# A gated cross-attention and adapter kernel: half of the row-sum products of the second query tile replaced by GpSimd additions, y normalised on ScalarE, and TensorE's end part reordered

## The chip, the cores and the metric

The kernel runs on 1 core of one Trainium2 chip. The metric is device microseconds of one execution. TensorE multiplies, VectorE (DVE), ScalarE (ACT) and GpSimd (POOL) work elementwise, SyncE (SP) issues most DMAs. Each engine runs its own list of instructions in order and waits on semaphores for the others.

## The reference

For 8 batches of x (256 x 512) with a context (256 x 128):

```python
# cross-attention: 16 query heads of 32, 4 key heads, causal
q = rope(rms_norm(layernorm(x)) * q_norm_w); k = rope(rms_norm(ctx) * k_norm_w); v = ctx
scores = where(causal, q @ k.T * 32 ** -0.5, -1e30)
x = x + tanh(g_xattn) * (softmax(scores) @ v) @ w_out.T
# ffn: 64 adapters of rank 16, the 4 with the largest norm are used
y = layernorm(x)
vecs = einsum('arh,bsh->bsar', A, y); routes = top-4 one-hot of norm(vecs) / 4
v = einsum('bsa,bsar->bsr', routes, vecs)
delta = einsum('bsa,ajr,bsr->bsj', routes, B, v)
x = x + tanh(g_ffn) * (y @ W.T + bias + delta)
```

All of it is float32.

## The kernel before

The work is a software pipeline over batches. `run` (L329) calls each engine's `step(i, here, before)` for i = -1 to 8. In step i stage A is the attention of batch i with projection and y; stage F is the feed-forward part of batch i - 1; stage N prepares queries and keys of batch i + 1; X loads and takes statistics for batch i + 2. Steps 1 to 5 have all four (2 to 5 are one loop body), step 6 lacks X, step 7 has F and A, step 8 only F, step 0 only A, N and X. The 256 tokens of a batch are two tiles of 128 (t = 0, 1).

Weights and operands of the large products are split into a high and a low float32r part, and a product is the sum of high x high, high x low and low x high (`products`, L469).

**Attention.** `scores` (L486) gives VectorE the row maxima (`maxima_of`). `scores_T` (L612) computes transposed scores in 12 units; ScalarE takes their exponentials into `probs0` (tile 0) and `probs1` (tile 1, two key blocks; units 4 to 7 are the diagonal block, units 8 to 11 the first block, L840), and GpSimd zeroes what is above the diagonal in the 8 diagonal blocks (L1443). `attend(u)` (L638) has four parts: u = 0, 2 are the row sums of tile 0, 1 (`ones` times the exponentials) and u = 1, 3 are the exponentials times `values`. For tile 1 each runs over two key blocks and four key heads, 8 products, where four heads, each of 32 output partitions, go side by side. `inverse_sums` and `quotient` (L1170, L1184) make the attention output on VectorE, ScalarE rounds it to `o_hi` (L846), VectorE makes `o_lo` (L1192), and `project(t)` (L683) multiplies with w_out.

**The y chain.** `residual` (L1225), per tile: x1 from the projection, `bn_stats`, `bn_aggr`, variance plus epsilon into `r_rms`; GpSimd raises it to -0.5 (L1454); VectorE meanwhile does `spread_low` (half of `u_lo`), then normalises into `scratch` (L1247). TensorE transposes (`y_transposed`, L479), ScalarE rounds (`high_y`), VectorE takes the low part (`y_low`).

**Feed-forward.** `choose` (L1150) multiplies the adapter vectors by the spread routes and, in steps with A, adds them up on VectorE, so that `chosen_sum` (L655) is one product; in step 8 it is 8 products that follow the picks. ScalarE copies its result to `v_hi`, VectorE makes `u_hi` (`spread_v`, L1202), `v_lo` and `u_lo`. `delta_high(t)` (16 products) and `delta_low(t)` (8) add to the accumulator of tile t, `result` (L1256) writes x_out.

**Order.** TensorE's order is written out by hand in its step (L751 to L820), VectorE's in L1327 to L1384, ScalarE's in L926 to L982, GpSimd's in L1432 to L1461. PSUM has 8 banks; two are the accumulators, six are given out in turn by `_unit_order` (L47), and `take` (L448) waits for the reader of the unit that held the bank before. In SBUF `u_hi` lies on the first half of `probs1`, `q_hi` and `q_lo` on `vecs`.

**SP's queue.** After `low_queries` and `low_keys` SP copies queries and keys of the next batch by 24 DMAs into `q_stack` and `k_stack`, group by group (L428), for the next step's scores; the shift row follows later (L409). It waits for `k_lo_ready` and `q_lo_ready`.

TensorE's end part of a step (L799 to L820):

```python
attend(2); attend(3)          # A
chosen_sum()                  # F
project(0); project(1)
delta_high(0); delta_high(1)
y_transposed(0); delta_low(0)
y_transposed(1); delta_low(1)
```

## Time and profile before

| what | value |
|---|---|
| median of 3 runs | 456.59 us (456.06 to 456.78) |
| the profiled execution | 456.31 us, span 454.6 us |
| PE busy | 425.8 us, 94% of the span |
| DVE / ACT / POOL busy | 357.0 / 171.2 / 107.9 us |
| granted TensorE clock | 0.999 |
| DMA | 41.92 MB, mean 92 GB/s |

The span is what the trace covers; the execution's own time is 1.7 us longer. Rows give start and duration in us from the span's start; a group gives busy us and the mean ns of one instruction, and the idle time of the engine before it with what ended it. A float32 product (`ones`, `values`, `spread_sum`) shows as two instructions. Durations of pipelined instructions overlap: the distance between two starts is what one costs in a full stream.

### The profile page before, as it was taken

The numbers are of one execution on the slowest core, as the hardware profiler recorded it, in microseconds if no ns is written. First come the engines' busy times: TensorE is split into PE (matmuls) and PEld (weight loads), VectorE is DVE, ScalarE is ACT, GpSimd is POOL, SyncE is SP. The second block draws the span as 40 slices with busy tenths as digits, with TensorE's granted clock in tenths as the row PEclk, the third lists the DMA queues.
The fourth block names the chain that finished last, engine by engine and source line by source line (L and its number), as shares of the span: only waits on it lengthen the run. The fifth ranks groups of instructions, "written<-read, shape, count | busy, mean of one in ns | idle before, by whom it ended". The sixth has DMA issues, their size and how long they took to land.

```text
span 454.6 us, 8603 instructions
## 1 busy us (share of the span) xinstructions
PE 425.8 (94%) x2811; PEld 330.6 (73%) x2811; DVE 357.0 (79%) x1121; ACT 171.2 (38%) x311; POOL 107.9 (24%) x116
## 2 busy tenths in 40 slices
PE   0569999999999999999999999999999999899997
PEld 0354797488966898488966898478956898478875
DVE  4899998888988888888978888888968873784061
ACT  1469665701454133701454033701454023701320
...
DMA packets 23627, 41.92 MB, mean 92 GB/s; under 512 B 4177, under 2 KB 11441, under 8 KB 23601
## 3 DMA queue, kind: packets, MB, share of 16 engines
...
q14 instruction: 12, 0.09, 0.1%
...
## 4 chain that ended last, share of the span: by engine, by line
PE 87%; DVE 6%; DMA 3%; ACT 1%; issue 1%; POOL 0%; DVEq 0%
PE acc L472 38%; PE bank L472 19%; PE bank L651 9%; PE bank L495 6%; PE bank L618 4%; DMA x_next<-in_x 3%; PE bank L680 2%; PE bank L582 2%; PE bank L483 2%; PE bank L634 2%; ACT probs L844 1%; PE bank L669 1%; PE acc L696 1%; PE bank L663 1%; DVE probs L1125 1%
## 5 line engine op out<-in xcount | busy, mean ns | idle before, releaser
L1125 DVE CUSTOM_DVE_ANT_0 probs<-bank,const 128x128 f32<-128x128 f32 (+1 forms) x248 | 72.9, 353 | 11.8 <-PE bank L495 10.6
L844 ACT ACTIVATE probs<-bank 128x512 f32<-128x512 f32 x94 | 48.8, 612 | 30.3 <-PE bank L618 27.7
L1448 POOL TENSOR_SCALAR_AFFINE_SELECT probs<-probs 128x512 f32<-128x512 f32 x56 | 40.7, 760 | 68.5 <-ACT probs L844 68.5
L1454 POOL TENSOR_TENSOR r_rms<-r_rms,minus_half 128x1 f32<-128x1 f32 x16 | 21.5, 1346 | 139.4 <-DVE r_rms L1240 139.4
L862 ACT CAST yT_hi<-bank 128x512 fp32r<-128x512 f32 x16 | 9.4, 587 | 95.6 <-PE bank L483 95.6
L472 PE MATMUL acc<-w_b_hi,u_hi 128*128 128x512 f32 x128 | 34.3, 390 | 0.3 <-DVE u_hi L1204 0.3
L472 PE MATMUL acc<-w_b_lo,u_hi 128*128 128x512 f32 x128 | 34.2, 389 | 0.0
L1436 POOL TENSOR_TENSOR x_out<-x_res,gated_bias 128x1024 f32<-128x1024 f32 x8 | 19.2, 2396 | 61.5 <-DMA out<-x_out 41.2
L472 PE MATMUL acc<-w_b_hi,u_lo 128*128 128x512 f32 x128 | 33.3, 401 | 0.0
L495 PE MATMUL bank<-k_stack,q_stack 96*128 96x128 f32 (+1 forms) x224 | 30.5, 278 | 0.0
L495 PEld LDWEIGHTS bank<-k_stack,q_stack 96*128 96x128 f32 x224 | 28.2, 190 | 0.5
L472 PEld LDWEIGHTS acc<-w_b_hi,u_hi 128*128 128x128 f32 x128 | 24.0, 188 | 5.6 <-issue 0.7
L472 PEld LDWEIGHTS acc<-w_b_lo,u_hi 128*128 128x128 f32 x128 | 24.0, 188 | 5.0
L651 PE MATMUL bank<-probs,ones 128*32 128x512 f32 x192 | 23.9, 600 | 3.3 <-ACT probs L844 3.2
L472 PEld LDWEIGHTS acc<-w_b_hi,u_lo 128*128 128x128 f32 x128 | 23.0, 188 | 4.3
L618 PE MATMUL bank<-q_stack,k_stack 97*128 97x512 f32 x84 | 25.4, 410 | 0.0
L930 ACT ACTIVATE probs<-acc 128x512 f32<-128x512 f32 x16 | 9.6, 598 | 41.6 <-PE acc L472 41.5
L1156 DVE TENSOR_TENSOR vecs<-vecs,bank 128x512 f32<-128x512 f32 x32 | 19.9, 682 | 5.4 <-PE bank L634 5.4
L930 ACT ACTIVATE probs<-bank 128x512 f32<-128x512 f32 x16 | 9.6, 600 | 36.7 <-PE bank L472 36.7
L1133 DVE COPY norms<-bank 128x128 f32<-128x128 f32 x8 | 2.3, 292 | 26.6 <-PE bank L592 26.6
L651 PE MATMUL bank<-probs,values 128*32 128x512 f32 x184 | 22.6, 592 | 0.0
L1204 DVE TENSOR_TENSOR u_hi<-spread,v_hi 128x1024 fp32r<-128x1024 bf16 x16 | 18.8, 1219 | 2.6 <-ACT v_hi L978 2.6
...
## 6 DMA issues: line engine op xcount, KB each, us to landing
...
```

The source lines that it names most:

```text
L472: ins = nc.tensor.matmul(out, l, r, start=(first and k == 0), stop=(last and k == len(terms) - 1), skip_group_check=True)
L495: ins = nc.tensor.matmul(ps[:, k * SEQ:k * SEQ + keys], q_stack[0:SHIFT_ROW, h, t * P:(t + 1) * P], k_stack[0:SHIFT_ROW, h // GROUP, 0:key ...
L618: nc.tensor.matmul(ps[:, :], k_stack[0:SHIFT_ROW + 1, g, kb * P:(kb + 1) * P], q_stack[0:SHIFT_ROW + 1, g * GROUP:(g + 1) * GROUP, t * P:( ...
L651: ins = nc.tensor.matmul(ps[g * HD:(g + 1) * HD, :], l, pr, start=(kb == 0), stop=(kb == t), skip_group_check=True)
L844: nc.scalar.activation(to, bank("st", u, i)[:, :], ACT.Exp).then_inc(S["exp_done"], 1)
L930: nc.scalar.activation(squares[:, 2 * v:2 * v + 2, :], ps, ACT.Square).then_inc(S["squared"], 1)
L1125: dve.tensor_tensor_reduce(slot, ps[:, k * SEQ:k * SEQ + keys], mask[:, 2 * P - keys:2 * P], 1.0, LOWEST, ALU.add, ALU.max, to).then_inc(S ...
L1156: dve.tensor_tensor(part, part, bank("spread", v)[:, :].rearrange("p (k t) -> p k t", k=2), ALU.mult).then_inc(S["picked"], 1)
L1204: dve.tensor_tensor(to[:, js, :], spread[:, js, :], of[:, :].bitcast(F32).unsqueeze(1).broadcast_to([P, 4, SEQ]), ALU.mult).then_inc(S[rea ...
L1436: pool.tensor_tensor(x_out[:, :, :], x_res[:, :, :], gated_bias[:, :].unsqueeze(1).broadcast_to([P, TILES, DIM]), ALU.add).then_inc(S["bia ...
L1448: pool.affine_select(out=block_, in_=block_, compare_op=ALU.is_ge, fill=0.0, base=0, pattern=[[0, GROUP], [1, P]], channel_multiplier=-1). ...
L1454: pool.tensor_tensor(r_rms[:, t:t + 1], r_rms[:, t:t + 1], minus_half[:, 0:1], ALU.pow).then_inc(S["y_rooted"], 1)
```

## The change

- `attend(2)` is `attend(2, True)`: GpSimd first adds the two key blocks of `probs1` for each key head (four additions of 128 x 512) into a new tile `key_sums`, and the row sums of tile 1 are 4 products over it instead of 8 over the blocks. `key_sums` lies on the first half of `q_stack`, so the additions wait for the last transposed scores and SP's stacking waits for the attention products. The order is now `attend(3)`, chosen sum, `project(0)`, `attend(2)`, `delta_high(0)`, `project(1)`, `delta_high(1)`, and on as before.
- VectorE makes `u_hi` after quotient 0 and ahead of the sums of tile 1; it waits for `attend(3)` and the additions.
- y is normalised by ScalarE (scale `r_rms`, bias `r_shift`) in steps with F and A; the bias is minus the mean (VectorE, new) times the root (GpSimd, new).
- The chosen sum has no bank of its own any more; it takes the second half of the bank of the transposed keys. In step 8 it waits for the third spread copy.

```diff
@@ -59,10 +59,10 @@
     u += [("A", "pv", 0), ("A", "pv", 1)] + [("A", "st", n) for n in range(8, 12)]
     u += [("-", "none", n) for n in range(4, 6)]
     u += [("N", "qkT", 0), ("N", "qkT", 1), ("N", "qkT", 2)]
-    u += [("A", "pv", 2), ("A", "pv", 3), ("F", "vsum", 0)]
+    u += [("A", "pv", 3), ("A", "pv", 2), ("A", "proj", 0)]
 
     u += [("-", "none", n) for n in range(6, 9)]
-    u += [("A", "proj", 0), ("A", "proj", 1), ("A", "yT", 0), ("A", "yT", 1)]
+    u += [("A", "proj", 1), ("-", "none", 9), ("A", "yT", 0), ("A", "yT", 1)]
     return u
 
 
...
@@ -212,6 +213,7 @@
                     for k in range(2))
 
         block_maxima = nc.alloc_sbuf_tensor_at("block_maxima", [P, TILES, GROUP, P], F32, offset=at_stack)
+        key_sums = nc.alloc_sbuf_tensor_at("key_sums", [P, KV, GROUP * P], F32, offset=at_stack)
         flat_stack = q_stack[:, :, :].rearrange("p h s -> p (h s)")
         shift = flat_stack[:, TILES * DIM:2 * TILES * DIM].rearrange("p (t n q) -> p t n q", t=TILES, n=GROUP)
         ones_r = flat_stack[:, 2 * TILES * DIM:2 * TILES * DIM + P]
...
@@ -221,6 +223,10 @@
         banks = [ctx.enter_context(nc.psum_tensor(f"bank{k}", [P, 512], F32)) for k in range(BANKS)]
         acc = [ctx.enter_context(nc.psum_tensor(f"acc{t}", [P, 512], F32)) for t in range(TILES)]
 
+        def chosen_bank():
+
+            return bank("qkT", 2)[:, SEQ:]
+
         def bank(kind, n, b=None):
 
             if isinstance(b, int) and (b, kind, n) in FIRST_BANK:
...
@@ -428,6 +436,8 @@
                 if "N" in here:
                     wait(sp, "k_lo_ready", i + 1)
                     wait(sp, "q_lo_ready", i + 1)
+                    if "F" in here:
+                        wait(sp, "pv_done", i)
                     for g in range(KV):
                         stack_queries(sp, g)
                         stack_high_keys(sp, g)
...
@@ -635,15 +645,22 @@
                                                start=True, stop=True)
                     ins.then_inc(S["spread_done"], 1)
 
-                def attend(u):
+                def attend(u, summed=False):
 
                     t, with_values = u // 2, u % 2
                     if u == 0:
                         wait(pe, "values_loaded", i)
-                    if not with_values:
+                    if u in (0, 3 if summed else 2):
                         wait(pe, "masked", i, 4 * (t + 1))
                         wait(pe, "exp_done", i, (4, 12)[t])
                     ps = take("pv", u)
+                    if summed and u == 2:
+                        wait(pe, "key_summed", f)
+                        for g in range(KV):
+                            ins = nc.tensor.matmul(ps[g * HD:(g + 1) * HD, :], ones[:, :], key_sums[:, g, :],
+                                                   start=True, stop=True, skip_group_check=True)
+                        ins.then_inc(S["pv_done"], 1)
+                        return
                     for kb in range(t + 1):
                         for g in range(KV):
                             pr = probs1[:, g, kb, :] if t else probs0[:, g, :]
...
@@ -656,17 +673,18 @@
 
                     if not A:
 
-                        ps = take("vsum", 0)
+                        wait(pe, "spread_ready", f, 3)
                         for j in range(ROUTES):
                             if j % 2 == 0:
                                 wait(pe, "picked", f, j // 2 + 1)
-                            ins = nc.tensor.matmul(ps[:, 0:SEQ], spread_sum, vecs[:, j, :], start=(j == 0),
+                            ins = nc.tensor.matmul(chosen_bank(), spread_sum, vecs[:, j, :], start=(j == 0),
                                                    stop=(j == ROUTES - 1))
                         ins.then_inc(S["vsum_done"], 1)
                         return
                     wait(pe, "vsum_ready", f)
-                    ps = take("vsum", 0)
-                    nc.tensor.matmul(ps[:, 0:SEQ], spread_sum, ssqT[:, :], start=True, stop=True
+                    if N:
+                        wait(pe, "k_hi_ready", n)
+                    nc.tensor.matmul(chosen_bank(), spread_sum, ssqT[:, :], start=True, stop=True
                                      ).then_inc(S["vsum_done"], 1)
 
                 def qk_transposed(u, n=n):
...
@@ -797,19 +815,19 @@
                 if F and A:
                     base(1, 11, 12)
                 if A:
-                    attend(2)
-                    attend(3)
+                    attend(3, True)
                 if F:
                     chosen_sum()
                     if not A:
                         base(1, 5, 12)
                 if A:
                     project(0)
-                    project(1)
+                    attend(2, True)
                 if F:
                     pe.wait_ge(S["w_b_added"], 16)
                     delta_high(0)
                     if A:
+                        project(1)
                         delta_high(1)
                         y_transposed(0)
                     delta_low(0)
...
@@ -975,11 +993,18 @@
                     quotient_hi(0)
                 if "F" in here:
                     wait(act, "vsum_done", f)
-                    nc.scalar.copy(v_hi[:, :], bank("vsum", 0)[:, 0:SEQ]).then_inc(S["v_hi_ready"], 1)
+                    nc.scalar.copy(v_hi[:, :], chosen_bank()).then_inc(S["v_hi_ready"], 1)
                 if "A" in here:
                     quotient_hi(1)
                     for t in range(TILES):
-                        high_y(t)
+                        wait(act, "y_rooted", i, 2 * t + 2)
+                        wait(act, "x1_ready", i, t + 1)
+                        nc.scalar.activation(scratch[:, t, :], x_res[:, t, :], ACT.Identity,
+                                             bias=r_shift[:, t:t + 1], scale=r_rms[:, t:t + 1]
+                                             ).then_inc(S["y_ready"], 1)
+                        if t:
+                            high_y(0)
+                    high_y(1)
 
             run(act, step)
 
...
@@ -1167,10 +1192,10 @@
 
             sums = scratch[:, 0, :]
 
-            def inverse_sums(b, t):
-
-
-                wait(dve, "pv_done", b, 2 * t + 1)
+            def inverse_sums(b, t, summed=False):
+
+
+                wait(dve, "pv_done", b, 4 if summed and t else 2 * t + 1)
                 if t:
                     wait(dve, "quotient_ready", b, t)
                 dve.transpose(sums, bank("pv", 2 * t, b)[:, :]).then_inc(S["sums_taken"], 1)
...
@@ -1234,16 +1259,19 @@
                                              ).then_inc(S["x1_ready"], 1)
                     wait(dve, "x1_ready", b, t + 1)
                     did(dve.bn_stats(r_stats[:, t, :], x_res[:, t, :]))
-                    settled_wait(dve, "y_step", b, 2 * t + 1)
+                    settled_wait(dve, "y_step", b, 3 * t + 1)
                     did(dve.bn_aggr(r_aggr[:, t, :], r_stats[:, t, :]))
                     settle()
+                    did(dve.tensor_scalar(r_shift[:, t:t + 1], r_aggr[:, t, 0:1], -1.0, None, ALU.mult))
                     dve.tensor_scalar(r_rms[:, t:t + 1], r_aggr[:, t, 1:2], EPS, None, ALU.add
                                       ).then_inc(S["var_ready"], 1)
                     if f is not None:
                         spread_low(f, t)
                     elif isinstance(b, int) and b == 0:
                         row_statistics(2, (t,))
-                    wait(dve, "y_rooted", b, t + 1)
+                    if f is not None:
+                        continue
+                    wait(dve, "y_rooted", b, 2 * t + 2)
                     dve.tensor_scalar(scratch[:, t, :], x_res[:, t, :], r_aggr[:, t, 0:1], r_rms[:, t:t + 1],
                                       ALU.subtract, ALU.mult).then_inc(S["y_ready"], 1)
 
...
@@ -1350,19 +1378,20 @@
                 if "A" in here:
                     inverse_sums(i, 0)
                     quotient(i, 0)
-                if "A" in here:
-                    inverse_sums(i, 1)
                     quotient_lo(i, 0)
-                    quotient(i, 1)
-                if "A" in here:
-                    quotient_lo(i, 1)
                 if "F" in here:
                     wait(dve, "spread_ready", f)
                     wait(dve, "v_hi_ready", f)
                     if "A" in here:
-                        wait(dve, "pv_done", i)
+                        wait(dve, "pv_done", i, 3)
+                        wait(dve, "key_summed", f)
                     spread_v(0, u_hi, v_hi, "u_hi_ready")
                     spread_v(1, u_hi, v_hi, "u_hi_ready")
+                if "A" in here:
+                    inverse_sums(i, 1, True)
+                    quotient(i, 1)
+                    quotient_lo(i, 1)
+                if "F" in here:
                     v_low(f)
                     if "N" in here:
                         low_keys(n)
...
@@ -1448,10 +1477,21 @@
                         pool.affine_select(out=block_, in_=block_, compare_op=ALU.is_ge, fill=0.0, base=0,
                                            pattern=[[0, GROUP], [1, P]], channel_multiplier=-1
                                            ).then_inc(S["masked"], 1)
+                if "A" in here and "F" in here:
+                    settled_wait(pool, "masked", i)
+                    settled_wait(pool, "st_done", i)
+                    for g in range(KV):
+                        settled_wait(pool, "exp_done", i, 2 * KV + g + 1)
+                        pool.tensor_tensor(key_sums[:, g, :], probs1[:, g, 0, :], probs1[:, g, 1, :], ALU.add
+                                           ).then_inc(S["key_summed"], 1)
                 if "A" in here:
                     for t in range(TILES):
                         wait(pool, "var_ready", i, t + 1)
                         pool.tensor_tensor(r_rms[:, t:t + 1], r_rms[:, t:t + 1], minus_half[:, 0:1], ALU.pow
+                                           ).then_inc(S["y_rooted"], 1)
+                        wait(pool, "y_step", i, 3 * t + 3)
+                        wait(pool, "y_rooted", i, 2 * t + 1)
+                        pool.tensor_tensor(r_shift[:, t:t + 1], r_shift[:, t:t + 1], r_rms[:, t:t + 1], ALU.mult
                                            ).then_inc(S["y_rooted"], 1)
                 if here == "ANX":
                     for g in range(2):
```

## Rows read from the trace of the kernel before

**Rows 1.** the page's engine shares: busy us (share of the span) xinstructions

```profile
PE 425.8 (94%) x2811; PEld 330.6 (73%) x2811; DVE 357.0 (79%) x1121; ACT 171.2 (38%) x311; POOL 107.9 (24%) x116
```

**Rows 2.** the page's chain of waits that ended last, by engine

```profile
PE 87%; DVE 6%; DMA 3%; ACT 1%; issue 1%; POOL 0%; DVEq 0%
```

**Rows 3.** timeline, TensorE, middle step: start us, us, engine, line, operation, count [idle]

```profile
241.22 1.92 PE L651 MATMUL bank<-probs,ones 128*32 128x512 f32 x16
...
244.79 0.70 PE L669 MATMUL bank<-ssqT,const 128*128 128x256 f32 x2
...
248.09 1.07 PE L472 MATMUL bank<-w_o_hi,o_hi 128*128 128x512 f32 x4
...
250.81 1.07 PE L472 MATMUL acc<-w_b_hi,u_hi 128*128 128x512 f32 x4
...
258.06 0.60 PE L483 MATMUL bank<-const,scratch 128*128 128x128 f32 x4
258.42 2.09 PE L472 MATMUL acc<-w_b_hi,u_lo 128*128 128x512 f32 x8
...
262.63 1.08 PE L495 MATMUL bank<-k_stack,q_stack 96*128 96x128 f32 x8
```

**Rows 4.** timeline, VectorE, the same stretch

```profile
239.83 0.71 DVE L1176 STREAM_TRANSPOSE scratch<-bank 128x512 f32<-128x512 f32 x1
...
241.61 0.69 DVE L1189 TENSOR_TENSOR scratch<-bank,scratch 128x512 f32<-128x512 f32 x1
...
247.05 0.69 DVE L1194 TENSOR_TENSOR o_lo<-scratch,o_hi 128x512 fp32r<-128x512 f32 x1 [0.69 <-ACT o_hi L848]
247.66 2.35 DVE L1204 TENSOR_TENSOR u_hi<-spread,v_hi 128x1024 fp32r<-128x1024 bf16 x2
249.93 0.42 DVE L1199 TENSOR_TENSOR v_lo<-bank,v_hi 128x256 fp32r<-128x256 f32 x1
250.26 0.41 DVE L1222 TENSOR_TENSOR k_lo<-bank,k_hi 128x256 fp32r<-128x256 f32 x1
...
251.79 0.74 DVE L1232 SCALAR_TENSOR_TENSOR x_res<-bank,gates,x_res 128x512 f32<-128x512 f32 x1
...
253.65 1.22 DVE L1204 TENSOR_TENSOR u_lo<-spread,v_lo 128x1024 fp32r<-128x1024 bf16 x1
...
255.77 0.74 DVE L1232 SCALAR_TENSOR_TENSOR x_res<-bank,gates,x_res 128x512 f32<-128x512 f32 x1
```

**Rows 5.** timeline, ScalarE, the exponentials of tile 1's second key block

```profile
238.99 2.06 ACT L844 ACTIVATE probs<-bank 128x512 f32<-128x512 f32 x4
```

**Rows 6.** timeline, GpSimd: the root in the middle step and in step 0

```profile
253.82 1.45 POOL L1454 TENSOR_TENSOR r_rms<-r_rms,minus_half 128x1 f32<-128x1 f32 x1 [14.91 <-DVE r_rms L1240]
...
52.24 0.57 POOL L1454 TENSOR_TENSOR r_rms<-r_rms,minus_half 128x1 f32<-128x1 f32 x1 [16.08 <-DVE r_rms L1240]
```

**Rows 7.** groups by line and shape: count, then busy us, mean ns, idle

```profile
L1436 POOL TENSOR_TENSOR x_out<-x_res,gated_bias 128x1024 f32<-128x1024 f32 x8 | 19.2, 2396 | 61.5 <-DMA out<-x_out 41.2 <-issue 20.3
...
L352 POOL TENSOR_TENSOR k_cos<-x_out 128x64 f32<-128x64 f32 x4 | 1.3, 324 | 0.0
...
L934 ACT ACTIVATE normed<-x_next,row_shift,rms 128x512 f32<-128x512 f32 x12 | 9.1, 806 | 1.3 <-DVE row_shift L1027 1.3
...
L1164 DVE TENSOR_TENSOR vecs<-vecs 128x512 f32<-128x512 f32 x7 | 7.0, 1002 | 0.2
```

**Rows 8.** timeline of the last step: TensorE, VectorE, ScalarE

```profile
434.53 3.69 PE L663 MATMUL bank<-vecs,const 128*128 128x256 f32 x16 [0.22 <-DVE vecs L1156]
...
440.10 1.17 PE L472 MATMUL acc<-w_b_hi,u_hi 128*128 128x512 f32 x4 [0.26 <-DVE u_hi L1204]
...
433.69 2.48 DVE L1156 TENSOR_TENSOR vecs<-vecs,bank 128x512 f32<-128x512 f32 x4 [0.49 <-PE bank L634]
...
434.41 2.38 ACT L963 CAST spread<-bank 128x512 bf16<-128x512 f32 x4 [4.25 <-DVE vecs L1156]
```

**Rows 9.** timeline, SP's DMA queue: the first stacking transfer of the step

```profile
251.95 0.54 SPq L269 DMA_DIRECT2D q_stack<-q_hi  x1
```

10 lines of the change are left out of this document (6 added, 4 removed).

## The prediction, made before the changed kernel ran

> **What bounds the kernel now.** I read the page's engine shares first, then the chain of waits, then the timeline of one middle batch (step i = 4, from 236 us to 263 us), engine by engine, and last the two steps that differ. TensorE is busy 94% of the span [rows 1] and 87% of the chain that ended last is its work [rows 2]: the reader is to see a kernel in which every microsecond of matmul removed from the stream is a microsecond won, if nothing new makes TensorE wait. The middle steps repeat (every 51.27 us in the chain); in the end part of one, TensorE has no gap [rows 3]: two attention products of tile 1 (241.22 to 244.79), the chosen sum and projection 0 (to 248.09), projection 1 (to 250.81), both high deltas (to 258.06), then transpose of y 0, low delta 0, transpose of y 1, low delta 1, and at 262.63 the next step's scores. VectorE is the near second: between 247 and 256 it too runs almost without a gap [rows 4]. What hides the y chain (residual, statistics, root, normalise) today is its cover: VectorE's rounds for the two tiles start at 251.79 and 255.77, 3.98 apart [rows 4], so y 1 is ready by 259.75, and TensorE asks for it behind the high deltas, a transpose and low delta 0, at 260.34 (258.06 + 0.36 + 1.92).
>
> I measure against the profiled execution: span 454.6 us, 456.31 us whole; the median of the runs is 456.59. The difference worked out below is added to the median. 0.2% of it, about what a measurement can tell from no change, is 0.9 us.
>
> **1. Half the row-sum products of tile 1.** The four rounds from 241.22 to 244.79 take 3.57 us, 0.89 us each [rows 3]. The change drops one in each of steps 1 to 7: 7 x 0.89 = 6.2 us off TensorE. This is the whole gain.
>
> **2. GpSimd's four additions.** They may start when exponentials 8 and on are there and the last scores are done, about 239.75 [rows 5]. The trace has no 512-wide addition there; the 1024-wide one takes 2.40 us and the 64-wide one 0.32 [rows 7], so a line through both gives 1.30, 1.23 back to back: 4.92 us. The bounds are 0.71 (VectorE's pass of that size [rows 4]) and 2.40. But GpSimd and VectorE get in each other's way: a 128x1 power takes 0.57 us in step 0 and 1.45 in the middle, where it starts just after VectorE's 1.22 us product of `spread` and `v_lo` and ends 0.40 after it [rows 4, 6]; and VectorE's 512-wide sum of `vecs`, both inputs in SBUF, takes 1.00 beside GpSimd's last select where 0.69 is usual for that size [rows 4, 7]. In the new order one such VectorE operation, the low part of quotient 0 (243.0), falls among the additions: the last sum is ready at 245.5, not 244.7.
>
> The rule behind these rows is in the Trainium skill, "SBUF — State Buffer" (its section on the two sides of SBUF): the second port pair is an exclusive lock, held for the whole instruction by whichever of a GpSimd operation and a VectorE one with two SBUF inputs came first. If the two merely shared bandwidth, the root would come up to 0.88 us sooner and the sum below would shrink by 6 x 0.9 = 5 us. The rows side with the lock.
>
> **3. VectorE's new order.** The products `u_hi` now stand before the sums of tile 1 and wait for the additions: 245.5 + 0.05 to 247.8 (2.27 from their start to the next operation) [rows 4]. TensorE, meanwhile: product 3 to 243.0, chosen sum and projection 0 (3.30) to 246.3, the halved sums 0.89 to 247.2, ended with the last one's flow at 247.36; VectorE could take them at 247.43, so it is VectorE that is late: call D = 247.8 the start of the inverse sums. From D on all comes from [rows 4]: transposes and quotient 2.47 (239.83 to 242.30), the idle 0.69 for ScalarE's rounding, low quotient 0.61 to the start of `v_lo`, then 1.86 with keys and queries to the residual of tile 0 at D + 5.62 = 253.4 (251.79 before, though projection 0 has long been there), 1.93 with one small new product to `u_lo` half 0, which ends at D + 8.77. The normalise operations leave VectorE, so the second round comes 3.07 after the first (1.93 and 1.14 of `u_lo`) rather than 3.98: `u_lo` half 1 ends at D + 11.84 = 259.65.
>
> **4. The y chain is longer and its cover shorter.** Root: `u_lo` end + 0.40 [rows 6]. Then GpSimd's new 128x1 product of shift and root: nearest is the 64-wide 0.32 (above) and nothing (below); 0.23 with its wait. Then ScalarE: two normalisations of the same form, with row scale and shift, stand at a mean of 806 ns [rows 7]; I take 0.8, between 0.52 (one of four exponentials in a row [rows 5]) and 0.9. With the handovers y 0 is at D + 10.3 = 258.1 and y 1 at D + 13.4 = 261.2.
>
> TensorE wants them earlier. High delta 0 (3.62) 247.2 to 250.8; projection 1 must wait for its rounded quotient (D + 3.2 = 251.0), to 253.7; high delta 1 to 257.35; there y 0 is wanted, stall 0.8. Transpose 0.36, half of low delta 0, then `u_lo` half 1 (0.2 to 0.3), and at 260.7 y 1 is wanted, stall 0.5. Transpose 0.36, low delta 1 1.93: the scores start at D + 15.7 = 263.5, where they stood at 262.63. **Each of steps 1 to 6 gets longer by 0.87**, 5.2 us: 1.8 of stalls against 0.89 won. In step 7 there are no keys or queries to prepare (250.26 to 251.79, 1.53 less on VectorE), its chain and TensorE's stream meet about even, and it wins 0.8.
>
> **5. The edges.** The chosen sum moves to the other half of a bank that `spread` 2 held. In the last step it must now wait for ScalarE's third spread copy. Before, it followed the first pick: 434.53 [rows 8]. Picks come 0.62 apart from 433.69, so the third copy is done at 435.6 + 0.6, and the sum starts at about 436.3: 1.75 late. Nothing hides this: TensorE waits for `u_hi` behind it now already (0.26) [rows 8]. Bounds 1.2 and 2.4 (all four copies). In step 0 the new small product lies twice on a path that TensorE follows: 0.28 each, +0.55, at least nothing. Elsewhere the moved bank costs nothing: `k_hi` is rounded on ScalarE ahead of quotient 0, and that one's rounding is over before the chosen sum is asked for.
>
> SP's stacking DMAs now also wait for the attention products, over at 247.4; they follow the low queries in any case, 1.6 late, 253.5 for 251.95 [rows 9]. Group 0's six issues, some 0.63 apart, are out 3.8 after the first; scores want them landed 10.0 after it (263.5), where today it is 10.7 (262.63): 6.2 are left for the last landing instead of 6.9. If that cover went, every step would lose by as much as a group is late.
>
> **Sum:** 6 x 0.87 - 0.8 + 1.75 + 0.55 = **+6.7 us, 463.3**.
>
> **Rivals.**
> *Covered (faster).* The chain D to y 1 fits behind TensorE's work: then 6.2 is won, less the 2.3 of the edges: -3.9, 452.7. It decides at a chain of about 1.8 us less per step than mine; for it speaks that VectorE gives up 0.91 us of normalising and waiting in each round; against it that VectorE's end part is without gaps and now starts behind GpSimd. Chance 0.13.
> *Half covered (no change).* About 1.1 us per step shorter, as if the root were not held up. 456.6, chance 0.09.
> *Additions out of the way.* Third sum ready by 245.1, so D = 247.43, and ScalarE's pass 0.6: +0.3 a step, 6 x 0.3 + 1.5 = +3.3, 459.9. Chance 0.15.
> *Additions held up twice.* If also VectorE's transposes and quotient 0 block GpSimd (each addition is stopped), the sums are ready at 246.7, D = 249.0: +2.07 a step, +0.4 in step 7, in all +15: 471.7. Against it: the 1024-wide addition keeps its 2.40 beside VectorE's one-input work. Chance 0.08.
> *Forecast*, 0.55.
>
> The likeliest is the forecast. Faster 0.13, same 0.09, slower 0.55 + 0.15 + 0.08 = 0.78. The range goes down to 456.0, taking in the half-covered case and leaving out the covered one, and up to 468.5 (a D up to 0.8 later), leaving out most of the case of additions held up twice.
>
> **What would show it.** In the changed profile: TensorE idle before both transposes of y with ScalarE's normalisation as releaser, some 0.8 and 0.5 us in each of steps 1 to 6; middle steps 52.1 us apart; four GpSimd additions of 1.2 to 1.9 us, the last ending near 4.3 us after the attention product of tile 1 starts; the residual of tile 0 some 1.6 us later against that start; TensorE idle about 2 us in the last step before the chosen sum, released by ScalarE. It is wrong if the transposes follow without a gap (covered), if the middle steps shrink to 50.4, or if the wait stands at the halved sums (GpSimd released them) instead.

## The result, and the profile after

The changed kernel takes 465.42 us (median of 4 runs, 465.24 to 465.74) where the kernel before took 456.68 in the same comparison: a ratio of 1.0193, 95% interval 1.0176 to 1.0211. It is 8.7 us slower. The forecast was 463.3, with a range of 456.0 to 468.5, so the side and the range held and the size was 2 us short. The profiled execution of after has a span of 463.9 us at a granted clock of 0.999, against 454.6 at 0.999: 9.3 us more, which the rest of this text accounts for.

The page of the changed kernel, its engine shares and its chain of waits by engine:

```profile
PE 429.7 (93%) x2755; PEld 326.8 (70%) x2755; DVE 368.1 (79%) x1123; ACT 181.9 (39%) x325; POOL 146.8 (32%) x160
...
PE 58%; issue 16%; DVE 10%; ACT 6%; POOL 5%; DMA 3%; SPq 1%; POOLq 0%; ACTq 0%; DVEq 0%
```

TensorE runs 56 instructions fewer than in [rows 1] (2755 for 2811; a float32 product is two) and is nevertheless busy 3.9 us longer: busy time is not work, as a group of products that waits in its middle counts through (low delta 0 below counts 2.32 for 2.09). In the chain its share falls from 87% [rows 2] to 58%. VectorE, ScalarE and GpSimd rise to 10, 6 and 5%, but what grows most is "issue", from 1 to 16%: time in which the engine on the chain waited for nothing that the page shows. In a middle step most of it is one piece, between GpSimd's additions and its root:

```profile
249.61 10.55 issue
```

The timeline below ends the same idle time (10.59) by VectorE's `r_rms`. So these 10.55 us are no cost of issuing; the chain was followed back through GpSimd, where VectorE's and TensorE's work was what held things up. For the cause the timelines are the better guide here.

The timeline of TensorE in the same middle step (i = 4), its end part:

```profile
245.79 1.92 PE L668 MATMUL bank<-probs,values 128*32 128x512 f32 x16
...
249.11 1.08 PE L482 MATMUL bank<-w_o_lo,o_hi 128*128 128x512 f32 x4
250.22 1.19 PE L482 MATMUL bank<-w_o_hi,o_lo 128*128 128x512 f32 x4
251.34 1.06 PE L660 MATMUL bank<-key_sums,ones 128*32 128x512 f32 x8
...
261.54 1.07 PE L482 MATMUL acc<-w_b_lo,u_hi 128*128 128x512 f32 x4
262.82 0.66 PE L493 MATMUL bank<-const,scratch 128*128 128x128 f32 x4 [0.21 <-ACT scratch L1002]
263.23 2.32 PE L482 MATMUL acc<-w_b_hi,u_lo 128*128 128x512 f32 x8
265.88 0.66 PE L493 MATMUL bank<-const,scratch 128*128 128x128 f32 x4 [0.34 <-ACT scratch L1002]
...
268.24 0.97 PE L505 MATMUL bank<-k_stack,q_stack 96*128 96x128 f32 x7
```

Against [rows 3], call A the start of tile 1's attention part (its row sums at 241.22 before, its products with `values` at 245.79 after). Two distances tell the step. From A to the end of the high deltas it was 258.06 - 241.22 = 16.84; it is now 261.54 + 0.91 - 245.79 = 16.66. The four products fewer show, then, as only 0.18. From there the transpose of y 0 comes 0.37 late (it follows ScalarE's normalisation), and from it to the transpose of y 1 it is 265.88 - 262.82 = 3.06 where it was 260.34 - 258.06 = 2.28: 0.78 more, some of it inside low delta 0 (2.32 for 2.09), which waits for the second half of `u_lo`. From there to the scores it is 2.36 for 2.29. (All these are distances between starts; the idle times in the rows, 0.21 and 0.34, are smaller.) So -0.18 + 0.37 + 0.78 + 0.07 = 1.04: scores stand at A + 22.45 for A + 21.41. The last 0.07 of the step's 1.11 lie ahead of A.

VectorE in the same stretch, then ScalarE (its first normalisation; the second starts at 265.02) and GpSimd:

```profile
247.57 2.59 DVE L1219 TENSOR_TENSOR o_lo<-scratch,o_hi 128x512 fp32r<-128x512 f32 x1 [0.69 <-ACT o_hi L866]
250.08 2.35 DVE L1229 TENSOR_TENSOR u_hi<-spread,v_hi 128x1024 fp32r<-128x1024 bf16 x2
252.47 0.72 DVE L1201 STREAM_TRANSPOSE scratch<-bank 128x512 f32<-128x512 f32 x1
...
258.11 0.74 DVE L1257 SCALAR_TENSOR_TENSOR x_res<-bank,gates,x_res 128x512 f32<-128x512 f32 x1
```

```profile
261.95 0.81 ACT L1002 ACTIVATE scratch<-x_res,r_shift,r_rms 128x512 f32<-128x512 f32 x1 [6.35 <-POOL r_shift L1494]
```

```profile
244.50 5.11 POOL L1485 TENSOR_TENSOR key_sums<-probs 128x512 f32<-128x512 f32 x4 [1.01 <-PE bank L628]
260.19 1.46 POOL L1490 TENSOR_TENSOR r_rms<-r_rms,minus_half 128x1 f32<-128x1 f32 x1 [10.59 <-DVE r_rms L1266]
261.73 0.19 POOL L1494 TENSOR_TENSOR r_shift<-r_shift,r_rms 128x1 f32<-128x1 f32 x1
```

The low part of quotient 0, 0.69 us in [rows 4], lasts 2.59: it starts at 247.57, in the middle of GpSimd's third addition, and ends (250.16) only after the fourth (244.50 + 5.11 = 249.61). `u_hi` starts behind it, the sums of tile 1 are taken at A + 6.68, and residual 0 stands at A + 12.32 where it stood at A + 10.57 [rows 4].

By stages, the starts of the scores being 56.88, 108.80, ... 365.21 before and 57.68, 110.88, ... 372.84 after: the start is 0.80 us longer, steps 1 to 6 are longer by 1.28, 1.33, 1.09, 1.11, 1.11 and 0.91 (6.83 in all; a middle step is 52.38 for 51.27), step 7 is 0.18 shorter, and the last step is 1.85 longer. The last step's chosen sum on TensorE, to set beside [rows 8]:

```profile
443.81 3.72 PE L680 MATMUL bank<-vecs,const 128*128 128x256 f32 x16 [1.94 <-ACT spread L981]
```

Before, the first pick let the chosen sum start 0.22 after TensorE had finished; now it waits 1.94 us, for ScalarE's copies of `spread`, which run from 441.98.

Step 0 lasts longer behind its residual 0, which stands at the same time in both (50.27 before, 50.29 after). From there to the scores it is 6.61 before (to 56.88) and 7.39 after (to 57.68). VectorE's normalisation now waits for GpSimd's small product in each of the two rounds:

```profile
53.25 0.55 DVE L1275 TENSOR_SCALAR scratch<-x_res,r_aggr,r_rms 128x512 f32<-128x512 f32 x1 [0.43 <-POOL r_shift L1494]
```

It starts 2.96 after residual 0 (2.58 before), and the second one 2.94 after residual 1 (2.56 before).

### The profile page after: what moved, and what is told of

Same layout as the page of the kernel before. It is cut to its first block, busy times and chain, and to the rows that moved or that the text cites. A ratio compares the mean times of both kernels' runs of the same rounds, so it can differ in the third digit from the quotient of the medians.

```text
span 463.9 us, 8673 instructions
## 1 busy us (share of the span) xinstructions
PE 429.7 (93%) x2755; PEld 326.8 (70%) x2755; DVE 368.1 (79%) x1123; ACT 181.9 (39%) x325; POOL 146.8 (32%) x160
## 4 chain that ended last, share of the span: by engine, by line
PE 58%; issue 16%; DVE 10%; ACT 6%; POOL 5%; DMA 3%; SPq 1%; POOLq 0%; ACTq 0%; DVEq 0%
PE acc L482 26%; PE bank L482 12%; PE bank L505 6%; POOL key_sums L1485 3%; DMA x_next<-in_x 3%; PE bank L628 3%; PE bank L668 3%; ACT probs L862 3%; ACT spread L981 2%; PE bank L592 2%; PE bank L644 2%; PE bank L493 1%; ACT scratch L1002 1%; PE bank L698 1%; DVE o_lo L1219 1%
## 5 line engine op out<-in xcount | busy, mean ns | idle before, releaser
L862 ACT ACTIVATE probs<-bank 128x512 f32<-128x512 f32 x94 | 48.7, 609 | 30.7 <-PE bank L628 27.8
L1485 POOL TENSOR_TENSOR key_sums<-probs 128x512 f32<-128x512 f32 x28 | 35.8, 1310 | 7.6 <-PE bank L628 6.1
L482 PE MATMUL acc<-w_b_hi,u_hi 128*128 128x512 f32 x128 | 35.3, 398 | 0.3 <-DVE u_hi L1229 0.3
L1002 ACT ACTIVATE scratch<-x_res,r_shift,r_rms 128x512 f32<-128x512 f32 x14 | 11.4, 815 | 58.6 <-POOL r_shift L1494 58.6
L482 PE MATMUL acc<-w_b_hi,u_lo 128*128 128x512 f32 x128 | 34.3, 407 | 0.0
L1219 DVE TENSOR_TENSOR o_lo<-scratch,o_hi 128x512 fp32r<-128x512 f32 x16 | 24.4, 1526 | 10.1 <-ACT o_hi L866 10.1
L866 ACT CAST o_hi<-scratch 128x512 fp32r<-128x512 f32 x16 | 10.0, 623 | 44.9 <-DVE scratch L1214 44.9
L1287 DVE SCALAR_TENSOR_TENSOR x_out<-acc,gates,x_out 128x512 f32<-128x512 f32 x16 | 12.0, 751 | 14.7 <-PE acc L482 14.6
```

The lines of the kernel that those rows point to most:

```text
L482: ins = nc.tensor.matmul(out, l, r, start=(first and k == 0), stop=(last and k == len(terms) - 1), skip_group_check=True)
L862: nc.scalar.activation(to, bank("st", u, i)[:, :], ACT.Exp).then_inc(S["exp_done"], 1)
L1219: dve.tensor_tensor(o_lo[:, t, :], scratch[:, 1, :], o_hi[:, t, :].bitcast(F32), ALU.subtract).then_inc(S["o_lo_ready"], 1)
L1485: pool.tensor_tensor(key_sums[:, g, :], probs1[:, g, 0, :], probs1[:, g, 1, :], ALU.add).then_inc(S["key_summed"], 1)
```

## The experiments

My theory after this result: the step is set by a chain from VectorE's `u_hi` and TensorE's halved sums (which meet at D = A + 6.7, the start of the inverse sums) through quotient 1, the low parts, residual, root and normalisation to both transposes of y. Rivals: GpSimd's additions are the cause by themselves; ScalarE's normalisation is; or TensorE's stream is, by products that cost more in their new place. Each run below was set beside runs of the kernel before on the same chip. All start from the changed kernel if not said otherwise; the edits are printed shortened; "middle step" is the distance between the scores of steps 3, 4 and 5.

| run | what is different | us | ratio (95%) | middle step |
|---|---|---|---|---|
| before | | 456.68 | 1 | 51.27 |
| after | | 465.42 | 1.0193 (1.0176 to 1.0211) | 52.38 |
| e1 | last step's sum in a free bank | 463.73 | 1.0159 (1.0142 to 1.0176) | 52.3 |
| e2 | low parts ahead of `u_hi` | 458.88 | 1.0056 (1.0036 to 1.0076) | 51.2 |
| e3 | no additions | 464.72 | 1.0171 (1.0148 to 1.0193) | 52.05 |
| e4 | VectorE normalises | 466.54 | 1.0219 (1.0200 to 1.0238) | 52.71 |
| e5 | fourth addition lets VectorE through | 467.52 | 1.0245 (1.0219 to 1.0270) | 52.56 |
| e6 | eight products again | 471.33 | 1.0320 (1.0304 to 1.0336) | 53.23 |
| e7 | e1, e2 and the start mended | 456.23 | 0.9988 (0.9979 to 0.9997) | 51.2 |
| e8 | e7 with e5's gap, `v_lo` behind the low quotient 0 | 455.99 | 0.9990 (0.9979 to 1.0001) | 51.17 |
| e9 | e7, `v_lo` as in e8, fourth addition on VectorE | 453.88 | 0.9935 (0.9921 to 0.9949) | 50.85 |
| e10 | e9 with eight products | 459.99 | 1.0072 (1.0057 to 1.0087) | 51.71 |
| e11 | `u_lo` behind both residuals | 462.63 | 1.0130 (1.0114 to 1.0147) | 51.79 |
| e12 | e9 without additions, sums beside attention | 452.34 | 0.9905 (0.9889 to 0.9922) | 50.61 |

### e1: the last step's wait

```diff
-                        wait(pe, "spread_ready", f, 3)
+                        wait(pe, "chosenT_ready", f)
...
-  matmul(chosen_bank(), spread_sum, vecs[:, j, :]
+  matmul(bank("proj", 0)[:, 0:SEQ], spread_sum, vecs[:, j, :]
```

> The changed kernel with one part undone: in the last step the chosen sum has a free bank and starts at the first pick, as before. My theory: the wait for the third spread copy is wholly on the path, so TensorE's idle time ahead of that sum (1.94 us in the changed kernel) falls to about 0.2, all other steps stay as they are (52.4 us apart in the middle), and the whole is 1.8 us shorter than the changed kernel: 463.6. Rival: the rest of the last step is bound by VectorE's products behind it, and less than 0.5 comes back.

Measured: 463.73, 1.7 us less, with the middle steps as they were. The row of the last step, TensorE:

```profile
442.24 3.69 PE L680 MATMUL bank<-vecs,const 128*128 128x256 f32 x16 [0.22 <-DVE vecs L1181]
```

The wait is back at [rows 8]'s 0.22, so the last step's loss was the bank that `spread` 2 held: from the transpose of y 0 in step 7 to the end it is 42.76 (419.44 to 462.2), as before the change (42.74), where the changed kernel has 44.58.

### e2: low parts ahead of u_hi

VectorE makes the low keys, low queries and `v_lo` while the additions run, and only then the low quotient 0 and `u_hi`; the chosen sum waits for `k_lo_ready`, whose bank it takes.

```diff
                     quotient(i, 0)
+                    low_keys(n); low_queries(n, 0); low_queries(n, 1)
+                    v_low(f)
                     quotient_lo(i, 0)
...
-                    v_low(f); low_keys(n); low_queries(n, 0); low_queries(n, 1)
```

> The changed kernel with VectorE's low parts of keys, queries and v moved into the time in which it waits for GpSimd's additions. My theory: the loss is the length of VectorE's chain from the inverse sums of tile 1 to y 1; it loses 1.86 us, y 0 and y 1 are there before TensorE asks, the idle time ahead of both transposes vanishes, and the middle steps are 51.1 to 51.3 us apart instead of 52.4: 6 x 1.1 = 6.6 less, 458.8. Rival one, the additions and the port they hold are the cost: the steps shrink by under 0.4, since the moved work only stands in that wait. Rival two, the longer way of y through GpSimd and ScalarE is the cost whatever precedes it: steps stay above 52.0.

Measured: 458.88 and 51.18 to 51.25 a step. VectorE (residual 0) and TensorE of the middle step:

```profile
252.89 0.74 DVE L1257 SCALAR_TENSOR_TENSOR x_res<-bank,gates,x_res 128x512 f32<-128x512 f32 x1
```

```profile
242.41 1.92 PE L668 MATMUL bank<-probs,values 128*32 128x512 f32 x16
...
259.13 0.60 PE L493 MATMUL bank<-const,scratch 128*128 128x128 f32 x4
...
261.42 0.60 PE L493 MATMUL bank<-const,scratch 128*128 128x128 f32 x4
```

Residual 0 stands at A + 10.48, as before the change (A + 10.57), and neither transpose shows idle time. From D (249.11) to the residual it is 3.78 where the changed kernel has 5.64. So taking 1.86 us of VectorE work from between D and the residual gives each middle step its 1.1 us back, with the additions, the halved sums and ScalarE's normalisation all still in the kernel. That does not make this work the only thing that counts: e3 and e11 shorten the same chain elsewhere and win 0.33 and 0.59. The work could be moved whole, because VectorE had time for it while the additions ran.

### e3, e5: are the additions the cause?

e3 leaves the additions out: the four products multiply a weight tile instead of `key_sums`, so the row sums of tile 1 are other numbers in steps 1 to 7.

```diff
-                        pool.tensor_tensor(key_sums[:, g, :], probs1[:, g, 0, :], probs1[:, g, 1, :], ALU.add
+                    pool.sem_inc(S["key_summed"], 4)
...
-   matmul(ps[...], ones[:, :], key_sums[:, g, :]
+   matmul(ps[...], ones[:, :], w_hi["o"][:, g, :].bitcast(F32)
```

> The changed kernel without GpSimd's four additions; the halved row sums multiply a fixed weight tile of the same shape instead, so the attention of tile 1 in steps 1 to 7 is divided by wrong sums. My theory: the additions hold VectorE up only until about 6.7 us after the first attention product of tile 1, where TensorE itself gives the sums at about 6.2; so the low quotient 0 no longer takes 2.6 us but 0.65, the inverse sums of tile 1 start 0.4 earlier, TensorE's 0.2 wait inside projection 0 goes, and the middle steps shrink by 0.4 to 0.5 only: 51.9 to 52.0, whole 462.5. Rival: the additions are the cause of the loss; then the steps fall to the 51.3 of before or under, 458.5.

VectorE of the middle step:

```profile
246.65 0.69 DVE L1219 TENSOR_TENSOR o_lo<-scratch,o_hi 128x512 fp32r<-128x512 f32 x1 [0.68 <-ACT o_hi L866]
248.10 2.36 DVE L1229 TENSOR_TENSOR u_hi<-spread,v_hi 128x1024 fp32r<-128x1024 bf16 x2 [0.76 <-ACT v_hi L996]
251.24 0.72 DVE L1201 STREAM_TRANSPOSE scratch<-bank 128x512 f32<-128x512 f32 x1 [0.78 <-PE bank L660]
```

TensorE of the middle step, and of the last step:

```profile
249.11 1.07 PE L482 MATMUL bank<-w_o_hi,o_lo 128*128 128x512 f32 x4
250.11 1.06 PE L660 MATMUL bank<-w_o_hi,ones 128*32 128x512 f32 x8
...
441.94 5.41 PE L680 MATMUL bank<-vecs,const 128*128 128x256 f32 x16 [1.94 <-ACT spread L981]
```

The middle step is 52.05, 0.33 less, where I had expected 0.4 to 0.5; a rival in which the additions cost all of it had 51.3. The low quotient is 0.69 again and `u_hi` starts at A + 3.22 instead of A + 4.29, yet VectorE then waits 0.78 for TensorE's sums: D moves only from A + 6.68 to A + 6.36. This 0.32 is TensorE's: projection 0's second and third group, which waited for the late low quotient, take 0.91 and 1.00 instead of 1.11 and 1.12. So the additions cost 0.33 a step, and they do it through TensorE.

The whole, 464.72, is 2.2 above the 462.5 expected. Steps 1 to 6 give 2.0 back where 2.4 to 3.0 were expected. The rest has to do with the clock, in the profiled execution at least: the page's row of granted clocks shows lower slices at both ends,

```profile
PEclk9988999999999999999999999999999999999989
```

and the mean is 0.989, where after has 0.999 and only nines. The last step's chosen sum has a granted clock of 0.68 and takes 5.41 us; after has 3.72 us at 1.00, behind the same 1.94 us without work. The four executions do not follow the clock alone: 463.14 and 464.23 at a mean of 1.0, 465.21 at 0.996, 465.44 at 0.989. e1 has the same low slices at its start (0.993). No run here shows what sets them, so e3 is read by its middle steps.

e5 makes GpSimd's fourth addition wait for the low quotient 0, so that VectorE gets the turn that I had forecast:

```diff
                         settled_wait(pool, "exp_done", i, 2 * KV + g + 1)
+                        if g == 3:
+                            wait(pool, "o_lo_ready", i, 1)
```

> The changed kernel with one wait more: GpSimd's fourth addition waits until VectorE has made the low part of quotient 0, so VectorE gets the port between the third and the fourth. My theory (the chain from u_hi on decides, and a pair of operations that both want the port go one after the other, whole): the low quotient takes about 1.4 us instead of 2.6 and ends 1.2 earlier, TensorE's 0.2 wait inside projection 0 vanishes, but the fourth addition and u_hi come 0.2 to 0.3 later, and the middle steps get longer by that: 52.6, whole 466.8. Rival: the 2.6 us low quotient, which holds up projection 0, is what cost the 0.3 per step that my prediction lacked; then the steps shrink to 52.1 or 52.2.

GpSimd of the middle step:

```profile
244.94 3.85 POOL L1487 TENSOR_TENSOR key_sums<-probs 128x512 f32<-128x512 f32 x3 [1.01 <-PE bank L628]
249.42 1.32 POOL L1487 TENSOR_TENSOR key_sums<-probs 128x512 f32<-128x512 f32 x1 [0.63 <-DVE o_lo L1219]
```

and VectorE:

```profile
250.84 2.36 DVE L1229 TENSOR_TENSOR u_hi<-spread,v_hi 128x1024 fp32r<-128x1024 bf16 x2 [1.50 <-POOL key_sums L1487]
253.12 0.71 DVE L1201 STREAM_TRANSPOSE scratch<-bank 128x512 f32<-128x512 f32 x1
```

52.56 a step: 0.18 worse. The gap of 0.63 gives the low quotient its turn but makes the last sum later, and `u_hi` waits for that. With A at 246.24, `u_hi` starts at A + 4.60 (after: 4.29), 0.31 later, and D is at A + 6.88 (6.68), 0.20 later; TensorE's sums end at A + 6.31 and are no longer the last. So the order of the two engines changes who is late. (The whole, 467.52 with single runs from 466.54 to 469.03, is 0.7 above the 466.8 expected; the profiled execution has 466.78.)

### e4: is ScalarE's normalisation the cause?

The normalisation goes back to VectorE and the product of shift and root is left out.

```diff
-                        nc.scalar.activation(scratch[:, t, :], x_res[:, t, :], ACT.Identity, bias=..., scale=...)
...
-                    if f is not None:
-                        continue
+                    wait(dve, "y_rooted", b, t + 1)
```

> The changed kernel with y normalised by VectorE as before (no second GpSimd product, no ScalarE pass). My theory: ScalarE's pass pays for itself here: without it y 0 comes 0.6 sooner, but VectorE's round for a tile grows from 3.06 back to 3.98, and y 1 comes 0.3 to 0.4 later, so the middle steps get longer by 0.3: 52.7, whole 467.4. Rival: the added GpSimd product and ScalarE's 0.8 us pass are what made the changed kernel slower; then the steps shrink by 0.5 or more, 462 or less.

Measured 466.54 with 52.71 a step, 0.33 worse. ScalarE's pass costs 0.81 in the place of VectorE's 0.55, and GpSimd's small product 0.19 with its handovers; but with them VectorE's second round starts 3.05 after the first instead of 3.98 (258.82 to 262.80 in e4). What TensorE waits for in e4 is not y: the transpose of y 0 stands without a gap, and the second half of low delta 0 waits 1.23 for the late half of `u_lo` (265.94, released by `u_lo`). This part of the change pays for itself. In step 0 the small product has no such return. Taking it out brings residual 0 to scores back from 7.39 to 6.61 (50.49 to 57.10), as before the change: 0.78, where the forecast had 0.55.

### e6, e10: what are four products worth?

Both run the four products twice over `key_sums` (so the sums of tile 1 are doubled), e6 on the changed kernel, e10 on e9.

```diff
+                        for kb in range(2):
                         for g in range(KV):
-                                                   start=True, stop=True, skip_group_check=True)
+                                                   start=(kb == 0), stop=(kb == 1), skip_group_check=True)
```

> The changed kernel with the removed products put back on top: the row sums of tile 1 run over the added blocks twice (8 products, sums doubled, so tile 1's attention is halved). My theory: TensorE's 0.89 us are only partly on the path. The sums would end at 7.2 us after the first attention product instead of 6.3, while VectorE is ready at 6.7, so the chain is put off by 0.5: middle steps 52.9, whole 469. In other words the four products that the change takes away are worth 0.5 here and not 0.9. Rival: they are worth their full 0.9 (53.3, whole 471.7), or nothing (52.4), since GpSimd is the last in any case.

Here my theory missed. I had VectorE late at D by some margin, so four more products would partly hide in it; the middle step grew by 0.85, to 53.23, as the rival had it. TensorE and VectorE of that step:

```profile
253.68 1.92 PE L661 MATMUL bank<-key_sums,ones 128*32 128x512 f32 x16
```

```profile
252.42 2.35 DVE L1230 TENSOR_TENSOR u_hi<-spread,v_hi 128x1024 fp32r<-128x1024 bf16 x2
255.67 0.72 DVE L1202 STREAM_TRANSPOSE scratch<-bank 128x512 f32<-128x512 f32 x1 [0.90 <-PE bank L661]
```

VectorE now waits 0.90 for TensorE, and its transpose starts 0.07 after the sums end (253.68 + 1.92 = 255.60). In the changed kernel it is the same 0.07: the sums end at 252.40, the transpose starts at 252.47. VectorE itself would have been free at 252.35 (`u_hi` takes 2.27 or 2.28 to the next start where nothing else holds it, as in e5). So TensorE's sums are the last there, by about 0.1. What is added to TensorE is paid in full, as here; what is added to VectorE only beyond that 0.1, as in e5. The forecast had TensorE 0.37 ahead.

> The same with the four removed products put back over the added blocks (sums doubled, so the attention of tile 1 is halved). In the changed kernel they were worth 0.85 per step, where I expected 0.5, because VectorE and the sums came at the same time. Theory now: with TensorE's stream as the bound they are worth 0.85 to 0.9 in each of the seven steps here as well: middle steps 51.75, whole 460. Rival: there is slack, and they cost under 0.5.

On e9, where nothing waits at y, the same four products cost 0.86 (51.71 for 50.85), and this was as expected. The gross value of what the change removes is thus 0.86 a step, near the 0.89 of the forecast; the changed kernel does not get it net.

### e7, e8, e9: what the change can give

e7 joins e1 and e2, and lets step 0's normalisation on VectorE wait for the root alone.

> The kernel of the moved low parts, with the last step's chosen sum in a free bank, and in step 0 VectorE no longer waits for GpSimd's second product before it normalises. My theory: the three places add up: 458.9 - 1.85 - 0.4 = 456.6, which is the kernel before; the middle steps stay at 51.2 (TensorE bound: the 0.9 saved is spent on 0.2 of waiting inside projection 0 and some 0.5 where products of different tile shapes meet). Rival: freeing one place shows another, and less than 1.5 of the 2.25 comes back.

Measured 456.23 (0.9988, interval 0.9979 to 0.9997): a tenth of a per cent from before. Four products fewer, no wait at y, and still only 0.06 less in a middle step. In the profiled execution step 1 is even 1.0 longer than before (52.92 for 51.92), nearly all of it ahead of A, where TensorE waits 0.6 for one of SP's stacking DMAs (69.16); e2, with the same order, has no such wait and 52.08. e8 tried to win more by e5's gap; it also puts `v_lo` behind the low quotient 0.

> The repaired kernel with the gap for VectorE between GpSimd's third and fourth addition, the low quotient ahead of v's low part. My theory: here TensorE's own stream decides and not the chain, so the same wait that costs in the changed kernel wins: projection 0 is no longer held up, 0.1 to 0.2 less per step, middle steps 51.0 to 51.1, whole 455.5. Rival: the later u_hi and inverse sums hold up projection 1's rounded quotient instead, and nothing is won or 0.1 is lost per step.

It won nothing that can be told (455.99): projection 0 is no longer held up (its second and third group take 0.91 and 1.00), but `u_hi` waits 1.16 for the fourth addition, and projection 1 then starts 1.07 behind the group ahead of it (0.90 in e7). e9 takes the conflict out another way: VectorE does the fourth addition itself, behind the low quotient 0, and GpSimd three.

```diff
-                    for g in range(KV):
+                    for g in range(KV - 1):
...
                     quotient_lo(i, 0)
+                    wait(dve, "masked", i); wait(dve, "st_done", i); wait(dve, "exp_done", i)
+                    dve.tensor_tensor(key_sums[:, KV - 1, :], probs1[:, KV - 1, 0, :], probs1[:, KV - 1, 1, :], ALU.add)
```

> The repaired kernel (low parts first, last sum in a free bank), with the fourth addition made by VectorE itself, in its idle time, instead of GpSimd. My theory: what is left of the change's gain is eaten by waits of 0.2 on either side of the port (TensorE for the low quotient 0, or for the rounded quotient 1) and by 0.3 to 0.5 where products of different tile shapes meet. With three additions GpSimd is done 2.5 us after the first attention product, before VectorE needs the port, so both waits go: the inverse sums start at 6.5 instead of 7.0, middle steps 50.9 (51.27 before the change), whole 454.0, 0.6% under the kernel before. Rival: the whole remaining loss is where the tile shapes meet, and the steps stay at 51.2: 456.

VectorE, then TensorE, of the middle step:

```profile
243.14 0.68 DVE L1219 TENSOR_TENSOR o_lo<-scratch,o_hi 128x512 fp32r<-128x512 f32 x1
243.74 0.69 DVE L1389 TENSOR_TENSOR key_sums<-probs 128x512 f32<-128x512 f32 x1
```

```profile
240.62 1.92 PE L668 MATMUL bank<-probs,values 128*32 128x512 f32 x16
242.47 0.70 PE L687 MATMUL bank<-ssqT,const 128*128 128x256 f32 x2
...
243.94 1.09 PE L482 MATMUL bank<-w_o_lo,o_hi 128*128 128x512 f32 x4
244.87 1.07 PE L482 MATMUL bank<-w_o_hi,o_lo 128*128 128x512 f32 x4
245.87 1.06 PE L660 MATMUL bank<-key_sums,ones 128*32 128x512 f32 x8
246.87 1.20 PE L482 MATMUL acc<-w_b_hi,u_hi 128*128 128x512 f32 x4
247.90 1.08 PE L482 MATMUL acc<-w_b_lo,u_hi 128*128 128x512 f32 x4
```

453.88 (0.9935, interval 0.9921 to 0.9949), faster than both kernels, with all of the computation. The low quotient is 0.68, VectorE's addition 0.69 where GpSimd's is 1.28, and TensorE's third projection group follows after 0.93 where it took 1.13 in e2 (the wait for `o_lo`). The step is 50.85 for e2's 51.2. Against e8, which has the same order on VectorE, the move of the fourth addition alone is worth 0.32 a step. The gain is not in step 1 (52.23 for 51.92 before), where TensorE waits 0.43 for a stacking DMA.

### e12: the place of the sums

e9 wins 0.42 a step, not 0.86. To see what remains, e12 puts the four products beside the attention products, of the same 128 x 32 shape. As the additions can't be ready there, it leaves them out and multiplies the weight tile, as e3.

```diff
                     attend(3, True)
+                    attend(2, True)
...
                     project(0)
-                    attend(2, True)
```

> The repaired kernel with no additions at all (the four products multiply a fixed weight tile, so the attention of tile 1 in steps 1 to 7 is divided by wrong sums) and with these four products directly behind the attention products of tile 1, where the shape of the tiles is the same (128 x 32 outputs), instead of between projection 0 and the high deltas (128 x 128). My theory: in the kernel with shared additions TensorE has no wait left, yet it wins 0.42 per step and not the 0.89 of four products; the rest is lost where the tile shapes meet, 0.1 each at three places, and in the products after them. Side by side most of it comes back: middle steps 50.5 (50.85 with shared additions), whole 451.5. Rival: the four products are simply dearer alone, wherever they stand; then the steps stay at 50.8.

TensorE of the middle step:

```profile
240.49 1.93 PE L668 MATMUL bank<-probs,values 128*32 128x512 f32 x16
242.23 1.04 PE L660 MATMUL bank<-w_o_hi,ones 128*32 128x512 f32 x8
243.20 0.70 PE L687 MATMUL bank<-ssqT,const 128*128 128x256 f32 x2
...
245.58 1.08 PE L482 MATMUL bank<-w_o_hi,o_lo 128*128 128x512 f32 x4
246.50 1.07 PE L482 MATMUL acc<-w_b_hi,u_hi 128*128 128x512 f32 x4
247.40 1.07 PE L482 MATMUL acc<-w_b_lo,u_hi 128*128 128x512 f32 x4
```

From start to start, the attention product takes 1.74, the sums 0.97, the third projection group 0.92 and the first delta group 0.90, where e9, with the sums between the last two, has 1.85, 1.00, 1.00 and 1.03: 0.35 in all. That the absence of the additions is not what shortens them is shown by e3, which has no additions either and the sums in the changed kernel's place: 1.86, 0.99, 1.00 and 1.04, as e9. So a group of four 128 x 32 products put alone into a stream of 128 x 128 ones costs 0.35 on top of the 0.86 that four products are worth beside their like. The steps differ by 0.24 (50.61 for 50.85) and my 50.5 was 0.1 too low, because e12 gives 0.13 back elsewhere: projection 1's first group takes 1.04 (0.91 in e9), its rounded quotient coming just as TensorE, now earlier, gets there.

### e11: the root behind u_lo

Both halves of `u_lo` go behind both residuals, so that no large VectorE operation follows the variance of tile 0.

```diff
-                    if f is not None:
-                        spread_low(f, t)
...
                     residual(i, f if "F" in here else None)
+                    spread_low(f, 0); spread_low(f, 1)
```

> The changed kernel with VectorE's two u_lo products (both inputs in SBUF, 1.22 us each) moved behind both residuals and variances. They then no longer stand between the tiles, GpSimd's root of tile 0 has the port to itself (0.57 us instead of 1.46), and only the root of tile 1 meets them, two back to back. My theory: y 0 is in time (no idle before its transpose). If GpSimd gets its turn between the two products, root 1 takes 1.46, y 1 comes 1.1 sooner, TensorE then waits for the u_lo halves instead, and the middle steps are 51.8, whole 461.9. If two back-to-back products keep GpSimd out until the second ends, as four additions kept VectorE out of the port for 2 us, root 1 takes about 2.6 us and the steps stay at 52.3. Rival to both (the y chain is not what sets the step): 52.4 whatever the roots do.

GpSimd, then VectorE, of the middle step:

```profile
259.00 0.55 POOL L1491 TENSOR_TENSOR r_rms<-r_rms,minus_half 128x1 f32<-128x1 f32 x1 [10.10 <-DVE r_rms L1266]
...
260.92 1.46 POOL L1491 TENSOR_TENSOR r_rms<-r_rms,minus_half 128x1 f32<-128x1 f32 x1 [1.10 <-DVE r_rms L1266]
262.45 0.70 POOL L1495 TENSOR_TENSOR r_shift<-r_shift,r_rms 128x1 f32<-128x1 f32 x1
```

```profile
260.75 2.35 DVE L1229 TENSOR_TENSOR u_lo<-spread,v_lo 128x1024 fp32r<-128x1024 bf16 x2
```

Root 0 takes 0.55 instead of 1.46, root 1 still 1.46. The step is 51.79 as expected, 0.59 better than the changed kernel; no transpose of y waits, and what TensorE waits for is `u_lo` (0.40, at 262.02). The whole is 0.7 above the 461.9 expected (462.63). The steps do not carry that: each of steps 1 to 6 is 0.55 to 0.66 shorter than in the changed kernel. The profiled start is 0.67 longer (scores at 58.35 for 57.68), and already at residual 0 of step 0 (50.95 for 50.29), ahead of anything that the edit touches.

## Why the prediction was right, and where not

**The mechanism of the loss was right.** The y chain moved behind TensorE's need for it, and the chain's times came out near the forecast ones, all from A: `key_sums` done at A + 3.8 (forecast A + 4.3), D at A + 6.68 (6.58), residual 0 at A + 12.32 (12.20), transpose of y 0 at A + 17.03 (16.88), of y 1 at A + 20.09 (19.98), scores at A + 22.45 (22.28). Both predicted waits stand in the trace with ScalarE's normalisation as releaser, and e2 removes both by removing VectorE work between D and the residual. The first wait is smaller than forecast, 0.37 for 0.8, as TensorE ends its high deltas at A + 16.66 and not at the forecast A + 16.13; the second is near, 0.78 for 0.5 and 0.25 inside low delta 0. SP's stacking starts at A + 12.57, and the next scores do not wait for it; ScalarE does, 0.67 in the middle step (before: nothing), with its copy into `vecs`, on which `q_hi` and `q_lo` lie. Ahead of A that costs the step at most 0.07.

**Step 1, the size of the gain, failed.** The forecast took four products for 0.89 off the stream. They are worth 0.86 by themselves (e6, e10), but in their new place they give back 0.35 where shapes meet (e9 against e12), and TensorE's wait for the late low quotient 0 gives back 0.3 more (second and third projection groups 1.11 and 1.12, in e9 0.93 and 1.00; e3 gives the same 0.3 back by leaving the additions out). 0.86 - 0.35 - 0.30 = 0.21 is left, and the trace shows 0.18. I had priced a moved group by its own time only. In steps 1 to 6, where the y chain decides, this shows as a smaller wait from y on (1.22 up to the scores, forecast 1.76). In step 7, where nothing waits at y, it is the miss itself: 0.18 won instead of 0.8.

**Step 2, the turns on the port, was half right.** The additions take 1.28 each (forecast 1.23), and VectorE and GpSimd do keep each other out. The low quotient 0 lasts 2.59, of which 2.04 lie before the end of the fourth addition. By the Trainium skill, "SBUF — State Buffer" (its section on the two sides), whoever starts first has the shared pair for the whole instruction and the other is fully blocked; the trace agrees with the block. That VectorE would get in where one addition ends and the next begins was my own inference, and it failed: it was ready 0.77 before the third addition ended (244.50 + 3 x 1.28 = 248.34), yet the fourth went first, in all 7 steps. The errors cancelled, which is luck: the sums were ready sooner (A + 3.8 for 4.3), the low quotient was over later, and `u_hi` started at A + 4.29, where the forecast had A + 4.33.

**Step 3, who is late at D, failed.** I had VectorE the later one, by 0.37: TensorE's sums at A + 6.21, VectorE at A + 6.58. VectorE would have come at A + 6.56, but the sums only let it start at A + 6.68, as projection 0's groups and the sums all take longer than I had them. So D came out 0.10 off although the engine that sets it was the other one. e3, e5 and e6 show it: `u_hi` 1.07 sooner wins only what TensorE gains, 0.33; `u_hi` 0.31 later costs 0.20 at D; and adding to TensorE costs its full 0.85. The rival "additions out of the way" had its last sum at A + 3.9 and was right in that (A + 3.8), but its D of A + 6.21 needed TensorE's sums to be there.

**Steps 4 and 5.** ScalarE's pass is 0.81 (forecast 0.8), the small product 0.19 (0.23), the root 1.46 with its 0.40 behind `u_lo` as in [rows 6]. The last step cost 1.85 (forecast 1.75; e1 recovers 1.7) and the start 0.80 (0.55). Of that 0.78 lie between residual 0 of step 0 and the scores, and e4 takes just these away: each of the two normalisations starts 0.38 later behind its residual, where I had put 0.28 for the small product.

**The sum.** 6.83 for 5.2 in steps 1 to 6, -0.18 for -0.8 in step 7, 1.85 for 1.75, 0.80 for 0.55: 9.3 for 6.7. The 1.6 of steps 1 to 6 are six times the middle step's 1.11 for 0.87, and 0.4 in steps 1 and 2, less 0.2 in step 6; in steps 1 and 2 the transpose of y 0 comes 0.42 and 0.44 later behind A than before, where it is 0.19 in the middle; in step 1 D is at A + 6.86, behind a low quotient of 2.78. Why these three steps stand off from the middle ones no run here isolates. Of the middle step's 0.24 too much, 0.17 lie behind A: 0.10 at D, the rest at the transposes and behind. Of the rivals, "covered" and "half covered" needed a chain shorter by 1.1 to 1.8 us; e2, e9 and e12 are what that looks like, and it takes another order on VectorE. "Held up twice" had D at A + 7.8, and it is at A + 6.68.
